# A later landing to wait for: the pause in each chunk of eleven indirect gathers, in a graph layer on one Trainium2 core

## The chip, the core and the metric

The program runs on one core of a Trainium2 chip. A core has a matrix engine (TensorE, PE in the profile, with its weight loads as PEld), VectorE (DVE), ScalarE (ACT), GpSimd (POOL), SyncE (SP), and 16 DMA engines that they share. The metric is the device time of one execution in microseconds: 3562.07 us, the median of three runs (3561.31 to 3562.54).

## The reference

The computation is one graph transformer layer on 3125 nodes of 256 features. The part that matters here is the relational graph network, which has three layers over the same 103125 edges:

```
def _rgcn_layer(x, W, root, bias, src, dst, seg):
    agg = jax.ops.segment_sum(x[src], seg, num_segments=N_REL * N_NODES)
    agg = agg.reshape(N_REL, N_NODES, -1)
    return jnp.einsum('rnd,rde->ne', agg, W) + x @ root + bias
seg = edge_type * N_NODES + dst          # 8 relations, edges sorted by dst
h = relu(layer 0), h = relu(layer 1), h = sigmoid(layer 2)
x = x + h + mix(layernorm(x))            # mix: linear attention, 4 heads of 32
x = x + ffn(layernorm(x))                # ffn: top 2 of 8 experts, 256 -> 1024 -> 256
```

`x[src]` is a gather of one row of 256 floats for each edge, in each of the three layers.

## The kernel before

**Tiles, chunks and spans.** The edges are cut into 806 tiles of 128. Eleven tiles are a chunk (CH = 11), three chunks a span (SPAN = 33 tiles), and there are 25 spans in a layer. The last span has 14 tiles, a chunk of eleven and one of three. So a layer has 74 chunks. SBUF has 33 slots for gathered tiles, and the slot of a tile is its place in its span. Slot 11a + j is tile j of chunk a.

**GpSimd** brings the rows in. For each chunk the function `span` (in the GpSimd block) first calls `ring` (L709). It waits until TensorE is through with the old tiles of these slots, and copies eleven columns of row numbers into `idx_ring`. Then come eleven indirect gathers (`gather`, L678). Each reads 128 rows of 256 floats (131072 bytes) from `rows_dram[l]` into one slot, and counts up that slot's own semaphore when it has landed. After tile j = 4 (`REST_AFTER = (4,)`) GpSimd waits for a landing before it issues tile 5; this is the line that the change touches. The helper `wait_apart` puts the wait on a nop of its own (L365), in front of the next gather. The first two chunks of layer 0 are gathered ahead of the loop without a pause (L672), and a chunk of three has no tile 4. In the last layer GpSimd also scatters two tiles of normalised rows for each span (`scatter`, L690), for the experts' part.

**TensorE** multiplies each gathered tile with a one-hot matrix of windows and relations (L1864 for the first 128 features, L1868 for the others, three tiles to a group). It waits for each slot's semaphore, and between tiles it does the node work of the span before (L1712, L1719), the attention, and in the last layer early experts (L1773, L1784). **VectorE** adds each group of three into the sums (L1459) and makes the one-hot matrices (L1381). **ScalarE** copies and applies the functions. **SyncE** issues the plain DMAs: weights, rows of the next layer, cleared rows, and in the last layer the early experts' weights.

The order on every engine is written out by hand. Nothing on the other four engines is altered.

Of the kernel before, what the change touches and what calls it, by code (L numbers as in the profile page):

```python
# [26 lines left out]
CH = 11  # L27
# [91 lines left out]
def gps_layer(nc, x, src, dst, etype, gw, groots, gbias, wqkv, wout, bout,  # L119
              Wr, br, ln_g, ln_b, W1, b1, W2, b2, out):  # L120
    ctx = ExitStack()
    with ctx:
# [217 lines left out]
        s_gath = [ctx.enter_context(nc.semaphore(f"gath{j}")) for j in range(SLOTS_G)]  # L340
# [15 lines left out]
        def wait(eng, s, v):  # L356

            if isinstance(v, int) and v <= 0:
                return
            eng.wait_ge(S[s] if isinstance(s, str) else s, v)  # L360

        def wait_apart(eng, s, v):

            wait(eng, s, v)
            eng.nop(nofuse=True)  # L365
# [48 lines left out]
        def is_int(v, n):  # L414
            return isinstance(v, int) and v == n
# [4 lines left out]
        def is_first(s):  # L420
            return is_int(s.m, 0)
# [4 lines left out]
        def chunks_of(s):  # L426

            return ((0, CH), (1, LAST_CHUNK)) if is_last(s) else ((0, CH), (1, CH), (2, CH))
# [6 lines left out]
        def gathered(l, slot, m):  # L435

            return ((NSPAN if slot < LAST_SPAN else NSPAN - 1) * l + m + 1) * 16
# [204 lines left out]
        def _(pool):  # L642
# [33 lines left out]
            for l in range(LAYERS):  # L676
                def gather(slot):
                    nc.gpsimd.indirect_dma_start(  # L678
                        out=gath[:, slot, :], out_offset=None, in_=rows_dram[l],
                        in_offset=bass.IndirectOffsetOnAxis(ap=idx_ring[:, slot:slot + 1], axis=0)).then_inc(s_gath[slot], 16)  # L680

                def scatter(t, b):

                    if is_int(t, 0):
                        pool.wait_ge(S["zero_st"], 16 * NT)
                    wait(pool, "scat_st", 16 * TOPK * t)
                    wait(pool, "xn2_made", t + 1)
                    wait_apart(pool, "routed", t + 1)
                    for c in range(TOPK):
                        nc.gpsimd.indirect_dma_start(out=xs_dram, out_offset=bass.IndirectOffsetOnAxis(ap=posc[b][:, c:c + 1], axis=0),  # L690
                                                     in_=xn2[b][c], in_offset=None).then_inc(S["scat_st"], 16)
# [3 lines left out]
                with pool.If(outside < 1):  # L695
                    wait(pool, "rows_st", 16 * (NT - 1) * l)

                    def ring(s, a, n):

                        used = -(-CH * (a + 1) // GT)  # L700
                        if is_first(s):
                            freed = GROUPS * (l - 1) + (SG * (NSPAN - 1) - (-CH // GT) if a == 0 else GROUPS) if l > 0 else 0
                        else:
                            freed = GROUPS * l + SG * (s.m - 1) + used
                        wait(pool, "group_mm", freed)
                        if l > 0 and is_first(s) and a == CPS - 1:
                            wait(pool, "miss_mm", l)
                        part = idx_part if l > 0 and is_first(s) and a == 0 else idx_i[:, bass.ds(CH * (CPS * s.m + a), n)]
                        nc.gpsimd.tensor_copy(idx_ring[:, CH * a:CH * a + n], part).then_inc(S["ix_ready"], 1)  # L709

                    def span(s):
                        for a, n in chunks_of(s):
                            if l == 0 and is_first(s) and a < AHEAD:
                                continue
                            ring(s, a, n)
                            if l > 0 and is_first(s) and a == 1:

                                wait(pool, "last_st", 16 * l)
                            wait(pool, "ix_ready", CHUNKS * l + CPS * s.m + a + 1)
                            pool.nop(nofuse=True)  # L720
                            for j in range(n):
                                gather(CH * a + j)
                                if j in REST_AFTER:
                                    wait_apart(pool, s_gath[CH * a + j - 4], gathered(l, CH * a + j - 4, s.m))
                        if final and not (is_int(s.m, 0) or is_int(s.m, 1)):
                            scatter(s.m - 2, s.par)

                    (last_spans if final else spans)(pool, span)
                    if final:
                        scatter(NT - 2, NT % 2)  # L730
                        scatter(NT - 1, 1 - NT % 2)
# [1340 lines left out]
```

## Time and profile before

| | us |
|---|---|
| median of the runs | 3562.07 |
| the profiled execution | 3557.07 |
| its span, first to last instruction | 3555.3 |
| GpSimd busy | 2479.1 (70%) |
| TensorE matmuls busy | 2895.4 (81%) |
| VectorE busy | 1199.7 (34%) |
| ScalarE busy | 399.6 (11%) |
| mean granted TensorE clock | 0.84 |

The profile has one row for each group of instructions of one source line, with its busy time, mean duration, and the idle time of the engine ahead of it. An idle time has a releaser, that is, the thing that came last before the instruction could start. "issue" there means that the profile shows nothing that was waited for. Layer 0 of the graph network lies at about 57 to 1100 us, layer 1 at 1100 to 2172 us, layer 2 at 2172 to 3303 us, and the rest is the experts' part.

### The profile page before, as it was taken

How to read it: one execution, taken by the hardware profiler on the slowest of the kernel's cores; microseconds unless marked ns; L12 is line 12 of the kernel's file. 1: busy time of each engine (PE TensorE's matmuls, PEld its weight loads, DVE VectorE, ACT ScalarE, POOL GpSimd, SP SyncE). 2: the span in 40 equal slices, each digit the busy share in tenths (PEclk: the TensorE clock that was granted, in tenths of full speed). 3: DMA queues.
4: the chain of work that ended last, by engine and by line, in shares of the span. 5: the costliest groups of instructions: out<-in, count | busy, mean ns of one | idle time of the engine just before them, and what ended most of it. 6: DMA issues, size and time to landing. Idle time of an engine off the chain costs nothing. (4 is left out here: it accounts for less than half of the span.)

```text
span 3555.3 us, 51934 instructions
## 1 busy us (share of the span) xinstructions
PE 2895.4 (81%) x16304; PEld 2538.6 (71%) x16304; DVE 1199.7 (34%) x2874; ACT 399.6 (11%) x1010; POOL 2479.1 (70%) x2784
## 2 busy tenths in 40 slices
PE   4777787877778888888888888777899989999885
PEld 3666676766666766767667667666788888888775
DVE  5222222222223322222222222433445444444313
ACT  1000000000000000000000000000222222222231
POOL 5777777777776777777777777777777777777243
PEclk7888888888877887777777778877899999999998
DMA  7444444444445333333333334333666666666775
GB/s 193 132 130 131 129 130 131 131 129 135 136 130 155 103 103 100 102 103 102 100 103 102 102 103 127 100 101 101 193 203 212 212 212 212 197 199 210 262 251 194
DMA packets 276981, 524.37 MB, mean 147 GB/s; under 512 B 60783, under 2 KB 180331, under 8 KB 276716
## 3 DMA queue, kind: packets, MB, share of 16 engines
q0 software_dynamic: 121152, 331.40, 31.4%
q1 hardware_dynamic: 154396, 190.17, 16.7%
q8 instruction: 53, 0.87, 0.1%
q10 hardware_dynamic: 1296, 1.24, 0.1%
q14 instruction: 84, 0.69, 0.1%
HBM read 458.71 MB, written 63.91 MB: 147 GB/s over the span
## 5 line engine op out<-in xcount | busy, mean ns | idle before, releaser
L678 POOL DMA_INDIRECT arena<-rows_dram,arena x2396 | 2280.9, 952 | 849.8 <-issue 673.7
L1864 PE MATMUL bank<-arena 128*128 128x128 f32 x4836 | 1117.5, 340 | 550.5 <-DMA arena<-rows_dram,arena 453.0
L1864 PEld LDWEIGHTS bank<-arena 128*128 128x128 f32 x4836 | 876.3, 229 | 767.2 <-DMA arena<-rows_dram,arena 459.4
L1459 DVE TENSOR_TENSOR arena<-arena,bank 128x256 f32 x807 | 340.0, 421 | 1806.8 <-PE bank L1868 1780.8
L1868 PE MATMUL bank<-arena 128*128 128x128 f32 x4836 | 820.0, 315 | 0.0
L1868 PEld LDWEIGHTS bank<-arena 128*128 128x128 f32 x4836 | 751.0, 231 | 1.7 <-issue 1.6
L1719 PE MATMUL bank<-arena 128*128 128x256 f32 x2400 | 603.7, 392 | 1.6 <-DVE zcol L1473 1.6
L1719 PEld LDWEIGHTS bank<-arena 128*128 128x128 f32 x2400 | 446.2, 199 | 50.8 <-issue 2.0
L1381 DVE TENSOR_TENSOR arena<-bank,arena 128x1408 f32<-128x1408 f32 x222 | 355.4, 1603 | 12.9 <-issue 11.4
L1773 PE MATMUL bank<-arena 128*128 128x128 f32 x1152 | 151.5, 288 | 0.0
L1773 PEld LDWEIGHTS bank<-arena 128*128 128x128 f32 x1152 | 148.0, 206 | 1.0
L880 ACT ACTIVATE arena<-bank 128x256 f32<-128x256 f32 x50 | 19.4, 387 | 1144.6 <-PE bank L1719 1144.6
L1362 DVE MEMSET arena<- 128x2048 f32 x73 | 128.8, 1765 | 27.6 <-issue 25.9
L1784 PE MATMUL bank<-arena 128*128 128x256 f32 x576 | 132.6, 383 | 4.5 <-ACT arena L914 4.4
L760 POOL DMA_INDIRECT ys_dram<-arena x56 | 54.5, 973 | 107.8 <-DMA arena<-xs_dram 54.8
L1784 PEld LDWEIGHTS bank<-arena 128*128 128x128 f32 x576 | 106.5, 190 | 20.8 <-issue 7.3
L914 ACT ACTIVATE arena<-bank,b1c 128x128 f32<-128x128 f32 x288 | 82.4, 368 | 328.2 <-PE bank L1773 327.8
L1712 PE MATMUL bank<-arena 128*128 128x256 f32 x300 | 105.6, 484 | 0.0
L690 POOL DMA_INDIRECT xs_dram<-arena x50 | 49.8, 995 | 61.8 <-DVE pending L1280 47.5
L1712 PEld LDWEIGHTS bank<-arena 128*128 128x128 f32 x300 | 61.5, 227 | 37.9 <-issue 31.2
L1650 PE MATMUL bank<-ident,arena 128*128 128x128 f32 x312 | 74.1, 327 | 13.6 <-DMA arena<-xs_dram 13.6
L1813 PEld LDWEIGHTS bank<-arena 128*128 128x128 f32 x640 | 75.2, 195 | 9.0 <-issue 8.6
(227 smaller groups left out, 1457.8 us busy)
## 6 DMA issues: line engine op xcount, KB each, us to landing
arena<-in_L_ffn_W_dram SPq DMA_DIRECT2D x112, 512.0 KB, 4.6
arena<-in_L_ffn_W_dram SPq DMA_DIRECT2D x44, 1024.0 KB, 8.0
arena<-rows_dram,arena POOLq DMA_INDIRECT x2418, 2.8
xs_dram<-zslot SPq DMA_DIRECT2D x25, 1224.0 KB, 5.9
arena<-xs_dram SPq DMA_DIRECT2D x56, 136.0 KB, 3.6
rows_dram<-arena SPq DMA_DIRECT2D x50, 128.0 KB, 2.9
arena<-in_L_gnn_weights_dram SPq DMA_DIRECT2D x6, 1024.0 KB, 11.4
arena<-ys_dram SPq DMA_DIRECT2D x8, 640.0 KB, 7.9
```

Source lines behind the costliest of these rows:

```text
L678: nc.gpsimd.indirect_dma_start(out=gath[:, slot, :], out_offset=None, in_=rows_dram[l], in_offset=bass.IndirectOffsetOnAxis(ap=idx_ring[:, ...
L914: m = nc.scalar.activation(hTe[:, h * HC // 2 + q, :], hid_bank(s, h)[:, q * P:(q + 1) * P], ACT.Gelu, bias=b1c[:, bass.ds(e, 1), h * HC / ...
L1362: nc.vector.memset(agg[:, :, :, at:at + P], 0.0).then_inc(S["agg_zero"], 1)
L1381: nc.vector.tensor_tensor(onehot[:, CH * half:CH * half + n, :], bank[IOTA_BANK][:, 0:WC].unsqueeze(1).to_broadcast([P, n, WC]), loc[:, ba ...
L1459: nc.vector.tensor_tensor(acc, acc, edge_bank(l, s, q)[:, 0:KD * WC].rearrange("p (k r n) -> p k r n", k=KD, r=REL), ALU.add).then_inc(S[" ...
L1712: nc.tensor.matmul(o, hT[0 if general else place_of(t, par) // P][:, k * P:(k + 1) * P], wroot[:, k, :], start=False, stop=False)
L1719: m = nc.tensor.matmul(o, agg[:, k, r, at:at + P], wrel[:, k, r * D:(r + 1) * D], start=False, stop=c == CALLS - 1)
L1773: m = nc.tensor.matmul(hid_bank(s, h)[:, q * P:(q + 1) * P], w1e[:, j, (h * HC // 2 + q) * P:(h * HC // 2 + q + 1) * P], xsT[c][:, j, :], ...
L1784: m = nc.tensor.matmul(o, hTe[:, q, :], w2e[:, q, :], start=q == 0, stop=q == HC - 1)
L1813: m = nc.tensor.matmul(o, w1s[c][:, k, q * P:(q + 1) * P], turned[:, k, :], start=k == 0, stop=k == KD - 1)
L1864: nc.tensor.matmul(edge_bank(l, s, q)[:, 0:WC], gath[:, slot, 0:P], onehot[:, slot, :], start=first, stop=last)
L1868: mm = nc.tensor.matmul(edge_bank(l, s, q)[:, WC:2 * WC], gath[:, v, P:2 * P], onehot[:, v, :], start=v == GT * q, stop=v == u)
```

## The change

GpSimd's pause after tile 4 of each chunk waited for the landing of tile 0 of that chunk. Now it waits for the landing of tile 3.

```
                             for j in range(n):
                                 gather(CH * a + j)
                                 if j in REST_AFTER:
-                                    wait_apart(pool, s_gath[CH * a + j - 4], gathered(l, CH * a + j - 4, s.m))
+                                    wait_apart(pool, s_gath[CH * a + j - 1], gathered(l, CH * a + j - 1, s.m))
```

No instruction is added, removed or moved; the wait stands at the same place with another semaphore. The rows below are GpSimd's at the first span of layer 1, of the kernel before: `gath0`, `gath11` and `gath22` are the semaphores of tile 0 of each of the three chunks.

```order
147 L709 COPY arena<-arena 128x11 [waits group_mm,rows_st]
148 L678 DMA arena<-rows_dram,arena 128x256 [waits ix_ready]
149 L678 DMA arena<-rows_dram,arena 128x256 x4
150 L678 DMA arena<-rows_dram,arena 128x256 [waits gath0]
151 L678 DMA arena<-rows_dram,arena 128x256 x5
```

And the same place in the changed kernel:

```order
147 L709 COPY arena<-arena 128x11 [waits group_mm,rows_st]
148 L678 DMA arena<-rows_dram,arena 128x256 [waits ix_ready]
149 L678 DMA arena<-rows_dram,arena 128x256 x4
150 L678 DMA arena<-rows_dram,arena 128x256 [waits gath3]
151 L678 DMA arena<-rows_dram,arena 128x256 x5
```

The sixth gather of the chunk now waits for the fourth, which was issued two places ahead of it, and not for the first, five places ahead. In the other chunks `gath14` and `gath25` stand for `gath11` and `gath22`.

## Rows read from the trace of the kernel before

**Rows 1.** The costliest groups: busy us, mean ns | idle before, releaser

```profile
L678 POOL DMA_INDIRECT arena<-rows_dram,arena x2396 | 2280.9, 952 | 849.8 <-issue 673.7
L1864 PE MATMUL bank<-arena 128*128 128x128 f32 x4836 | 1117.5, 340 | 550.5 <-DMA arena<-rows_dram,arena 453.0
```

**Rows 2.** GpSimd's waits over the whole span: us in total, times, longest

```profile
POOL arena L678 <- issue: 673.7, 2162, 2.8
POOL xs_dram L690 <- DVE pending L1280: 47.5, 3, 28.7
POOL arena L678 <- DMA arena<-rows_dram,arena: 6.5, 7, 1.7
```

**Rows 3.** GpSimd's timeline, one chunk of layer 0: start, duration, [idle before <-releaser]

```profile
1002.40 0.21 POOL L709 COPY arena<-arena 128x11 int32 x1
...
1007.15 0.95 POOL L678 DMA_INDIRECT arena<-rows_dram,arena  x1 [0.30 <-issue]
1008.40 0.95 POOL L678 DMA_INDIRECT arena<-rows_dram,arena  x1 [0.30 <-issue]
1009.66 0.95 POOL L678 DMA_INDIRECT arena<-rows_dram,arena  x1 [0.30 <-issue]
...
1016.88 0.20 POOL L709 COPY arena<-arena 128x11 int32 x1
```

**Rows 4.** The copies that open the chunks, by line: min/median/max ns, first and last start

```profile
L709 POOL COPY arena<-arena x220: 191/205/280, 57.4 to 3297.7; 128x11 int32 x87, 128x11 int32<-128x11 int32 x23
```

**Rows 5.** L678's landings, from its start, in 100:1220, 1220:2280, 2280:2600, 2600:2950, 2950:3300

```profile
DMA to landing us min/median/max: 2.7/2.8/9.8
...
DMA to landing us min/median/max: 2.6/2.8/6.9
...
DMA to landing us min/median/max: 2.7/2.8/8.2
...
DMA to landing us min/median/max: 2.6/3.8/8.1
...
DMA to landing us min/median/max: 2.7/4.5/8.3
```

**Rows 6.** GpSimd's timeline, one of the seven pauses that waited

```profile
2193.22 0.94 POOL L678 DMA_INDIRECT arena<-rows_dram,arena  x1 [0.30 <-issue]
2195.66 0.95 POOL L678 DMA_INDIRECT arena<-rows_dram,arena  x1 [1.49 <-DMA arena<-rows_dram,arena]
2196.91 0.95 POOL L678 DMA_INDIRECT arena<-rows_dram,arena  x1 [0.30 <-issue]
```

**Rows 7.** The chain that ended last, there and at another: start us, us, what

```profile
2188.19 6.71 DMA arena<-rows_dram,arena
...
2194.94 0.72 issue
...
3110.90 6.31 DMA arena<-rows_dram,arena
...
3117.25 0.72 issue
```

**Rows 8.** Stretches: length, busy PE, PEld, DVE, ACT, POOL, granted clock, DMA share, GB/s

```profile
150.00:500.00 350.00, 272.80 (x1488) 236.75 (x1488) 96.99 (x148) 18.92 (x64) 255.87 (x288) 0.83 0.44 131
1240.00:1600.00 360.00, 299.42 (x1427) 247.97 (x1426) 94.86 (x143) 10.40 (x32) 263.29 (x297) 0.76 0.35 102
2600.00:2950.00 350.00, 318.28 (x2120) 294.44 (x2121) 167.47 (x559) 84.13 (x188) 256.78 (x286) 0.95 0.64 204
```

**Rows 9.** TensorE's waits in 150:1090, then in 2600:3300

```profile
PE bank L1864 <- DMA arena<-rows_dram,arena: 201.3, 231, 4.4
...
PE bank L1864 <- DMA arena<-rows_dram,arena: 37.2, 33, 3.2
```

**Rows 10.** The chunks' copies on GpSimd's timeline in layer 2, first and last of 23

```profile
2598.81 0.20 POOL L709 COPY arena<-arena 128x11 int32 x1
...
2939.07 0.20 POOL L709 COPY arena<-arena 128x11 int32 x1
```

More of the change, by code:

```diff
@@ L723, in span @@
                                 if j in REST_AFTER:
-                                    wait_apart(pool, s_gath[CH * a + j - 4], gathered(l, CH * a + j - 4, s.m))
+                                    wait_apart(pool, s_gath[CH * a + j - 1], gathered(l, CH * a + j - 1, s.m))
                         if final and not (is_int(s.m, 0) or is_int(s.m, 1)):
```

## The prediction

> **What bounds the kernel now.** I read four views, in this order. The costliest groups come first [rows 1]. The gathers of L678 keep GpSimd busy for 2280.9 us in 2396 instructions, and GpSimd stands idle 849.8 us ahead of them. TensorE stands idle for 453.0 us until a gather has landed. So TensorE is the one that waits, although its busy share is the higher one.
>
> Then GpSimd's own waits [rows 2]. Nearly all that stands ahead of gathers is "issue": 673.7 us in 2162 pieces, some 0.31 us each, in which it waited for nothing. The pause after tile 4 ended last only 7 times, for 6.5 us together. It waits for a transfer started five gathers ago, which has nearly always landed. The longest wait for another engine, 28.7 us of 47.5, is for the scatters, behind the last gathers.
>
> The timeline of one chunk shows the pace [rows 3]. A gather takes 0.95 us, the next starts 0.30 us later, and nothing can be seen at the pause (between 1008.40 and 1009.66). A chunk takes 1016.88 - 1002.40 = 14.48 us. There are 220 such chunks in the loops [rows 4], and 220 x 14.48 is 3186 us of the 3555.3. This chain of GpSimd paces itself from its first copy at 57.4 to its last at 3297.7 us.
>
> Last, the stretches [rows 8] and TensorE's waits [rows 9]. In layer 0 TensorE waits 201.3 us of 940 for gathers. In the second half of layer 2 it is busy 318.28 of 350 us and waits only 37.2 of 700. It is near to being a bound there, but GpSimd still isn't waiting for it. Any time put into GpSimd's chain should therefore come out at the end.
>
> **How often the new wait counts.** A chunk of eleven has one pause and the last chunk of each layer has none: 220 - 3 = 217 pauses, 71 in layer 0, 73 in layer 1 and 73 in layer 2. None is removed, and no other instruction, DMA or queue is passed.
>
> **What one costs.** Count from the start of the fourth gather (tile 3). Without waiting, the sixth gather starts 1009.66 - 1007.15 = 2.51 us later [rows 3]. In the changed kernel it can start only after tile 3 has landed, and after GpSimd has started again.
>
> The landing: in layers 0 and 1 the median is 2.8 us from a gather's start [rows 5]. So the wait falls just beyond the 2.51 us, in the ordinary case and not in rare ones.
>
> The restart is what the rows of an ordinary chunk hide. Where a pause did wait, the first tile's gather started at 2188.19 and landed 6.71 us later, at 2194.90, and the held gather started at 2195.66 [rows 6, 7]. That is 0.76 us after the landing, of which 0.72 lie between the end of the nop and the gather. The other place gives 3110.90 + 6.31 = 3117.21 and 3117.25 + 0.72 = 3117.97, again 0.76 us [rows 7]. Between two gathers without a wait only 0.30 us of this is seen.
>
> One pause at the median landing: 2.8 + 0.76 - 2.51 = 1.05 us.
>
> The page "DMA: Bandwidth & Descriptors" of the Trainium skill (section "Anatomy of one DMA") puts a fixed 2.0 us or so on a GpSimd DMA, plus its bytes over 436 GB/s, and most of the fixed part on the wait for the last write's receipt. For 131072 bytes that would be 2.3 us by the page, and a pause would cost 0.55 us, some 119 us in all. The trace has 2.8 us for this very transfer and it is what I use.
>
> **The sum.** Layer 0: 71 x 1.05 = 75 us. Layer 1: 73 x 1.05 = 77 us. Layer 2 isn't uniform, as the experts' weights move beside the gathers and the DMA share goes from 0.44 and 0.35 to 0.64 [rows 8]. Its median landings are 2.8 us up to 2600, 3.8 to 2950 and 4.5 after that [rows 5]. Of its 73 pauses 23 fall in the second stretch (their copies run from 2598.81 to 2939.07, [rows 10]), 28 ahead of it and 22 behind it. With these landings they cost 28 x 1.05 = 29, 23 x 2.05 = 47 and 22 x 2.75 = 61 us, together 137 us. The lower bound is 73 x 1.05 = 77 us, if the collisions miss the fourth gather; the upper one 73 x 2.75 = 201 us, if all of layer 2 lands as its last stretch does. I take 120 us. It stays near the 137 of the rows, and a little below, since those medians hold all eleven tiles while the fourth has only three of its chunk ahead of it.
>
> Together 75 + 77 + 120 = 272 us. It lies on the path from end to end. Nothing hides it: GpSimd has no other work to do during a pause. What follows goes along: five or six gathers of the chunk, the copy of the next, and TensorE behind them. I give nothing back at the layers' ends: there GpSimd waits for rows that TensorE and ScalarE make from the last gathers, which come later by as much. Nor after the last gather, where the work is a chain of its own.
>
> The profiled execution took 3557.07 us; 3557.07 + 272 = 3829. The runs' median is 5 us above it, so on their scale 3562 + 272 = 3834 us, 7.6% more.
>
> **The rivals.**
>
> *The restart costs only what is seen between gathers.* If it is 0.30 us and not 0.76, a pause costs 0.59 us at the median landing, and the sum falls by 217 x 0.46 = 100 us to 172: 3734 us. For it speaks that a wait met in time costs nothing now. Against it are both rows at which a wait was not met. 5%.
>
> *TensorE takes the delay of layer 2.* If TensorE is the real pace there, GpSimd's pauses would fall into slack, and only layers 0 and 1 would pay: 3562 + 152 = 3714 us. For it speaks 318.28 busy of 350 [rows 8]. Against it: GpSimd would then have to wait ahead of its copies or gathers for TensorE, and it doesn't [rows 2]. 3%.
>
> *Layer 2 pays more.* The fourth gather lands in the thick of the weights each time, at the upper bound: 75 + 77 + 201 = 353 us, 3915 us. For it speaks that half of the landings after 2950 are over 4.5 us, up to 8.3; against it that the same transfers, stretched over a longer layer, lie less dense. 7%.
>
> *TensorE's clock falls and makes it the bound.* The granted clock is 0.76 in layer 1, a mix of 1.2 and 2.4 GHz. A TensorE that waits more may be granted less. Its 299.42 us at 0.76 would be 455 us at 1.2 GHz, against 360 us of GpSimd plus 25 pauses, 386 us. So this decides only when the mean grant falls below 299.42 x 0.76 / 386 = 0.59. With 1.2 GHz all through layers 0 and 1 it would cost about 95 us per 360 in layer 1 and 103 per 350 in layer 0, some 590 us over both, and with layer 2's 120 the time is 4272 us. TensorE stays well fed between the pauses, whose holes of about 1 us are shorter than its longest wait today, 4.4 us [rows 9]. 2%. The Trainium skill, on the page "TensorE: Matmul & The Clock Gate" (section "The HAM clock gate"), calls the throttled clock the default that activity lifts, which speaks for this rival as far as activity falls.
>
> *Faster: a drained queue makes the gathers behind the pause cheaper.* The place is the six gathers after each pause. If the 0.30 us between gathers comes from backlog, it could shrink once GpSimd has let transfers land. It decides from 1.05 / 6 = 0.175 us less each. At 0.10 instead of 0.30 us a chunk gains 1.20 and pays 1.05, so 217 x 0.15 = 33 us less: 3529 us. Against it: behind the pause that did wait, the next gather started after the same 0.30 us and took 0.95 [rows 6]. 2%.
>
> *The change does nothing.* If the pause were met in time anyway, it would be 3562 us. That needs landings under 1.75 us even with the restart, and the minimum is 2.6 [rows 5]. 1%.
>
> **How the numbers follow.** The forecast, GpSimd's chain longer by 272 us, has 80%, the rivals 5, 3, 7, 2, 2 and 1%. Its own range comes from layer 2 at 77 us (229 in all, 3791) and at 165, about halfway from my value to the upper bound (317, 3879). The low rivals at 3714 and 3734 and the high one at 3915 stay outside with most of their weight; I give 3785 to 3885. A difference under 0.2%, 7 us, is what a measurement of this kernel hardly tells from none. Faster by more than that has 2%, within it 1%, slower 97%.
>
> **What would show it.** In the profile after, GpSimd's idle time ahead of L678 that a gather's landing ended should go from 7 cases to about 217, for the idle gap of 0.30 plus the cost: some 1.35 us each in layers 0 and 1, more in layer 2, so 330 to 350 us in total. A chunk in layers 0 and 1 should take 14.48 + 1.05 = 15.5 us. GpSimd's busy time and the gathers' mean of 952 ns should not move, and TensorE should wait more for gathers. The restart is right if a landing and the held gather still stand 0.76 us apart. The forecast is wrong if a chunk takes about 15.1 us (the restart), if GpSimd begins to wait ahead of its copies for TensorE (the clock, or TensorE as the pace), if the gaps behind the pause are below 0.30 us, or if layer 2 grows by far more or less than 120 us.

## The result and the profile after

The changed kernel takes 3851.99 us, the median of eight runs (3847.73 to 3858.71). The kernel before, timed beside it, takes 3561.5 us. The ratio is 1.0819, 95% interval 1.0807 to 1.0831: slower by 8.2%, or 290.5 us. 3834 us was predicted, with 3785 to 3885 as the range.

| us | before | after |
|---|---|---|
| profiled execution | 3557.07 | 3856.98 |
| span | 3555.3 | 3855.2 |
| GpSimd busy | 2479.1 | 2483.3 |
| TensorE matmuls busy | 2895.4 | 3056.9 |
| mean granted TensorE clock | 0.84 | 0.80 |

The profiled pair differs by 299.9 us, as the one execution lies 4 us under its median and the other 5 us above. Sums over the trace are held against these 299.9 us.

The costliest groups of the changed kernel, in the columns of [rows 1]:

```profile
L678 POOL DMA_INDIRECT arena<-rows_dram,arena x2396 | 2285.7, 954 | 1142.4 <-issue 617.5
L1864 PE MATMUL bank<-arena 128*128 128x128 f32 x4836 | 1202.0, 357 | 689.3 <-DMA arena<-rows_dram,arena 618.0
```

The gathers themselves cost what they did, 954 ns against 952. All of the growth is idle time ahead of them: 1142.4 - 849.8 = 292.6 us. TensorE waits 165 us longer for gathers than in [rows 1]. Its busy time is up by 161.5 us without more work, at a lower granted clock; the sums below account for the total without it.

GpSimd's waits in the whole changed kernel, then the waits for landings in layer 0 (60 to 1170 us), layer 1 (1170 to 2325) and layer 2 (2325 to 3601). The columns are total us, times, longest:

```profile
POOL arena L678 <- issue: 617.5, 1950, 3.3
POOL arena L678 <- DMA arena<-rows_dram,arena: 353.7, 214, 5.5
POOL arena L678 <- POOL arena L709: 166.0, 215, 0.8
POOL xs_dram L690 <- DVE pending L1280: 46.7, 3, 28.3
...
POOL arena L678 <- DMA arena<-rows_dram,arena: 97.7, 70, 2.6
...
POOL arena L678 <- DMA arena<-rows_dram,arena: 97.2, 72, 4.5
...
POOL arena L678 <- DMA arena<-rows_dram,arena: 158.7, 72, 5.5
```

The pause that waited 7 times [rows 2] now waits 214 times. The other three of the 217 places waited too: the view counts them as "issue", with 3.31 us (gather at 884.20), 3.33 us (1928.39) and 1.60 us (2810.83). Take 0.30 us off each, the gap that stands between any two gathers, and the pauses cost 97.7 - 21.0 = 76.7 us in layer 0, 97.2 - 21.6 = 75.6 in layer 1 and 158.7 - 21.6 = 137.1 in layer 2. Together that is 289.4 us. The three others add 7.3 us. By the same reckoning the 217 pauses of the kernel before had 6.7 us, so the pauses grew by 290 us. There is no row in which GpSimd begins to wait for TensorE, and the waits ahead of the scatters are the same as before.

GpSimd's timeline of one chunk in layer 0 of the changed kernel, to be held against [rows 3]:

```profile
1000.08 0.20 POOL L709 COPY arena<-arena 128x11 int32 x1
...
1004.83 0.95 POOL L678 DMA_INDIRECT arena<-rows_dram,arena  x1 [0.30 <-issue]
1006.09 0.94 POOL L678 DMA_INDIRECT arena<-rows_dram,arena  x1 [0.30 <-issue]
1008.35 0.95 POOL L678 DMA_INDIRECT arena<-rows_dram,arena  x1 [1.31 <-DMA arena<-rows_dram,arena]
1009.60 0.94 POOL L678 DMA_INDIRECT arena<-rows_dram,arena  x1 [0.30 <-issue]
...
1015.55 0.21 POOL L709 COPY arena<-arena 128x11 int32 x1
```

The gap ahead of the sixth gather is 1.31 us and not 0.30. This gather starts 3.52 us after the fourth, where it was 2.51. All other gaps are as they were, those right behind the pause too, and the chunk takes 15.47 us instead of 14.48.

The restart can be read where the chain that ended last runs through a pause, here in layer 2 of the changed kernel (start us, us, what):

```profile
3106.91 6.94 DMA arena<-rows_dram,arena
3113.85 0.02 issue
3113.87 0.02 POOLq L365
3113.89 0.72 issue
3114.61 0.95 POOL arena L678
```

The landing at 3113.85, the nop of the pause, and 0.72 us in which nothing is seen before the gather starts: 0.76 us in all, the same as in [rows 7]. Over all 217 pauses of this trace the time from the awaited landing to the held gather is 0.74 to 0.78 us in 208, 0.85 to 0.86 in six, 1.08 in one, and 2.74 and 2.76 in the two that waited 3.3 us. The same two places wait some 2 us longer than their neighbours in the kernels below that wait for tile 2 or tile 4, too; why is open.

### The profile page after: what moved, and what is told of

The parts are those of the page before. It is cut to its first block and busy times, and to the rows that moved or that the text cites. A ratio compares the mean times of both kernels' runs of the same rounds, so it can differ in the third digit from the quotient of the medians.

```text
span 3855.2 us, 51934 instructions
## 1 busy us (share of the span) xinstructions
PE 3056.9 (79%) x16304; PEld 2662.3 (69%) x16304; DVE 1201.1 (31%) x2874; ACT 400.8 (10%) x1010; POOL 2483.3 (64%) x2784
## 5 line engine op out<-in xcount | busy, mean ns | idle before, releaser
L678 POOL DMA_INDIRECT arena<-rows_dram,arena x2396 | 2285.7, 954 | 1142.4 <-issue 617.5
L1864 PE MATMUL bank<-arena 128*128 128x128 f32 x4836 | 1202.0, 357 | 689.3 <-DMA arena<-rows_dram,arena 618.0
L1864 PEld LDWEIGHTS bank<-arena 128*128 128x128 f32 x4836 | 931.0, 241 | 939.8 <-DMA arena<-rows_dram,arena 627.2
L1868 PE MATMUL bank<-arena 128*128 128x128 f32 x4836 | 873.2, 330 | 0.0
L1868 PEld LDWEIGHTS bank<-arena 128*128 128x128 f32 x4836 | 803.1, 245 | 1.6 <-issue 1.4
L1719 PE MATMUL bank<-arena 128*128 128x256 f32 x2400 | 605.2, 392 | 1.6 <-DVE zcol L1473 1.6
L1719 PEld LDWEIGHTS bank<-arena 128*128 128x128 f32 x2400 | 446.6, 199 | 50.9 <-issue 2.0
L1773 PE MATMUL bank<-arena 128*128 128x128 f32 x1152 | 148.0, 284 | 0.0
L1773 PEld LDWEIGHTS bank<-arena 128*128 128x128 f32 x1152 | 144.6, 202 | 1.3 <-issue 0.4
L1784 PE MATMUL bank<-arena 128*128 128x256 f32 x576 | 138.2, 395 | 3.4 <-ACT arena L914 3.3
L1784 PEld LDWEIGHTS bank<-arena 128*128 128x128 f32 x576 | 110.6, 197 | 21.1 <-issue 5.6
L1712 PE MATMUL bank<-arena 128*128 128x256 f32 x300 | 107.5, 491 | 0.0
L1712 PEld LDWEIGHTS bank<-arena 128*128 128x128 f32 x300 | 62.8, 232 | 39.6 <-issue 32.6
L1813 PEld LDWEIGHTS bank<-arena 128*128 128x128 f32 x640 | 76.2, 197 | 8.7 <-issue 8.1
```

The lines of the kernel that those rows point to most:

```text
L678: nc.gpsimd.indirect_dma_start(out=gath[:, slot, :], out_offset=None, in_=rows_dram[l], in_offset=bass.IndirectOffsetOnAxis(ap=idx_ring[:, ...
L1712: nc.tensor.matmul(o, hT[0 if general else place_of(t, par) // P][:, k * P:(k + 1) * P], wroot[:, k, :], start=False, stop=False)
L1719: m = nc.tensor.matmul(o, agg[:, k, r, at:at + P], wrel[:, k, r * D:(r + 1) * D], start=False, stop=c == CALLS - 1)
L1773: m = nc.tensor.matmul(hid_bank(s, h)[:, q * P:(q + 1) * P], w1e[:, j, (h * HC // 2 + q) * P:(h * HC // 2 + q + 1) * P], xsT[c][:, j, :], ...
L1784: m = nc.tensor.matmul(o, hTe[:, q, :], w2e[:, q, :], start=q == 0, stop=q == HC - 1)
L1813: m = nc.tensor.matmul(o, w1s[c][:, k, q * P:(q + 1) * P], turned[:, k, :], start=k == 0, stop=k == KD - 1)
```

## Experiments

All are changes of the kernel before. In the first four only the pause differs; `W` stands for the line with `wait_apart`.

**How young the awaited gather is: tile 2 and tile 4.**

```
-  wait_apart(pool, s_gath[CH * a + j - 4], gathered(l, CH * a + j - 4, s.m))
+  wait_apart(pool, s_gath[CH * a + j - 2], gathered(l, CH * a + j - 2, s.m))   # wait_tile2
+  wait_apart(pool, s_gath[CH * a + j - 0], gathered(l, CH * a + j - 0, s.m))   # wait_tile4
```

> The pause waits for tile 2, three gathers back, so the sixth gather would start 3.76 us after tile 2's without a wait. Theory (a pause costs landing + 0.76 us of restart, less the time that already lies between the two gathers): 2.8 + 0.76 = 3.56 us is under 3.76, so most pauses are met in time and cost nothing; only landings above 3.0 us cost, mostly in layer 2: 15 to 60 us over the kernel before, 3577 to 3622 us. Rival (waiting for a younger gather drains the queue, and the loss grows evenly with how young it is): two thirds of the 290 us measured for tile 3, 3755 us.

> The pause waits for tile 4, the gather just issued; without a wait the sixth would start 1.25 us after it. Theory: 2.8 + 0.76 - 1.25 = 2.31 us for each of 144 pauses in layers 0 and 1, 333 us, and in layer 2 the 134 us measured for tile 3 plus 73 x 1.25 = 225 us: 558 us over the kernel before, 4120 us. Rival (an even loss by age, a third more than tile 3's 290): 3948 us.

Measured: tile 2 takes 3634.23 us (3617.89 to 3666.41) against 3555.08 for the kernel before beside it, ratio 1.0234 (1.0169 to 1.0299). Tile 4 takes 4097.48 us, ratio 1.1528 (1.1508 to 1.1548). So against waiting for tile 0, waiting for tile 2, 3 or 4 costs 79, 290 or 542 us. It is no even loss by age: the rival's 3755 and 3948 us are both missed, one from above and one from below. Tile 4 was expected at 4120 us and falls 16 us short of the 558 us more; layer 2 has 217 us by the trace, where 225 were expected. The loss begins where landing plus restart exceeds the time that lies between anyway, and it begins without a jump: in the tile 2 kernel a pause whose gather landed after 3.00 us paid nothing, and one whose gather landed after 3.08 us paid 0.09 us, the held gather again 0.76 us behind the landing.

For tile 2 that time is 3.76 us against 3.56 at the median landing. GpSimd's waits for landings show it, for layer 0, layer 1 and layer 2 (from 2240 us on; one more waited just before) of the tile 2 kernel (total us, times, longest):

```profile
POOL arena L678 <- DMA arena<-rows_dram,arena: 26.5, 19, 3.7
...
POOL arena L678 <- DMA arena<-rows_dram,arena: 3.5, 1, 3.5
...
POOL arena L678 <- DMA arena<-rows_dram,arena: 69.5, 26, 4.4
```

In layer 1, where hardly anything moves beside the gathers, one pause of 73 waited. In layers 0 and 2, where SyncE clears rows and loads experts' weights, 19 and 26 did. No run takes those transfers away, so that they cause it is read from where the waits lie and not shown by itself. The expected 15 to 60 us were too few, and its four runs spread over 48 us where the runs of the other six kernels here spread over 8 to 13. This pause pays for late landings only, which would explain the spread if they change from run to run; only one of the four was profiled.

For tile 4, this is the pause in layer 0 (GpSimd's timeline):

```profile
1005.93 0.95 POOL L678 DMA_INDIRECT arena<-rows_dram,arena  x1 [0.30 <-issue]
1009.42 0.94 POOL L678 DMA_INDIRECT arena<-rows_dram,arena  x1 [2.54 <-DMA arena<-rows_dram,arena]
1010.67 0.95 POOL L678 DMA_INDIRECT arena<-rows_dram,arena  x1 [0.30 <-issue]
```

The held gather starts 3.49 us after the one awaited, as it did 3.52 us after tile 3 in the changed kernel. What differs is how much of it GpSimd had used for other gathers. Even behind this pause, which waits for the youngest gather, the next gap is 0.30 us and the gather 0.94: here a drained queue makes nothing faster.

**No pause.** `W` and its condition are left out.

> No pause in any chunk. Theory (a pause met in time is free): 7 waited for 6.5 us in all, so within 10 us of the kernel before, 3552 to 3562 us. Rival (the pause keeps the queue from filling up): the landings or the gaps between gathers grow and it is slower than before, over 3580 us.

Measured: 3549.76 us against 3555.08, ratio 0.9984 (0.9974 to 0.9993), 0.16% less. The pause as it stood cost some 5 us, near the 5.7 us that its pauses had beyond the usual gap of 0.305 us; the seven of [rows 2] are 4.4 of these. It protected nothing that can be measured here: the rival of a queue that fills up falls.

**Layer by layer.** The changed wait in layers 0 and 1, the old one in layer 2:

```
+  back = 4 if final else 1
+  wait_apart(pool, s_gath[CH * a + j - back], gathered(l, CH * a + j - back, s.m))
```

> The pause waits for tile 3 in layers 0 and 1 and for tile 0 in layer 2, as before. Theory (GpSimd's chain is the pace in every layer, each layer pays for itself): 144 x 1.05 = 151 us to 160 us over the kernel before, 3712 to 3722 us; the changed kernel's rest, some 134 us, belongs to layer 2. Rival (TensorE's lower clock or a shifted start of layer 2 costs beside the pauses): over 3735 us. Rival (layer 2 pays less than its pauses and layers 0 and 1 more): also over 3735 us, with chunks of layers 0 and 1 longer than 15.5 us.

Measured: 3717.09 us, ratio 1.0455 (1.0438 to 1.0473), that is 162 us over the kernel before, where 151 to 160 were expected. The whole change costs 290.5, so layer 2 accounts for about 128 us, near the 137 of the trace. TensorE is busy 91% of the second half of layer 2 [rows 8] and still does not swallow GpSimd's delay. Both rivals, which wanted over 3735 us, fall.

**One pause elsewhere, and two pauses.** The pause waits for the tile before the last one issued, as in the changed kernel:

```
-REST_AFTER = (4,)
+REST_AFTER = (9,)       # at_tile9
+REST_AFTER = (4, 8)     # two_pauses
```

> One pause in each chunk as in the changed kernel, but after tile 9, for the landing of tile 8. Theory (the place in the chunk makes no difference where landings don't): chunks of 15.5 us in layers 0 and 1, as measured for the changed kernel, and about the same time, 3852 us, up to 30 us more where layer 2's later tiles land later. Rival (what counts is that the copy and its restart follow the pause closely: the pause's wait overlaps with the wait that the chunk's opening has anyway): chunks under 15.2 us and a time under 3790 us.

> Two pauses in each chunk, after tiles 4 and 8, each for the landing of the tile before the last one issued (3 and 7). Theory (GpSimd's chain is the pace and each pause pays landing + 0.76 - 2.51 us by itself): in layers 0 and 1 a chunk takes 14.48 + 2 x 1.05 = 16.6 us, in layer 2 the second pause meets landings that were longer there, 3 to 4 us on the mean, and pays 130 to 170 us: 580 to 620 us over the kernel before, about 4140 us. Rival (the second pause finds a queue that the first has emptied and is cheaper, or TensorE has become the pace in between): under 4080 or, if GpSimd begins to wait for TensorE ahead of its copies, over 4200 us.

Measured: after tile 9, 3864.88 us, ratio 1.0874 (1.0856 to 1.0893) to 3551.61 us. With two pauses, 4108.65 us, ratio 1.1565 (1.1545 to 1.1584). GpSimd's timeline, first of the one after tile 9, then of a whole chunk with two:

```profile
1016.66 0.95 POOL L678 DMA_INDIRECT arena<-rows_dram,arena  x1 [0.30 <-issue]
1018.97 0.95 POOL L678 DMA_INDIRECT arena<-rows_dram,arena  x1 [1.36 <-DMA arena<-rows_dram,arena]
1019.92 0.20 POOL L709 COPY arena<-arena 128x11 int32 x1
1020.87 0.97 POOL L678 DMA_INDIRECT arena<-rows_dram,arena  x1 [0.75 <-POOL arena L709]
```

```profile
1001.62 0.20 POOL L709 COPY arena<-arena 128x11 int32 x1
...
1009.87 0.94 POOL L678 DMA_INDIRECT arena<-rows_dram,arena  x1 [1.33 <-DMA arena<-rows_dram,arena]
1011.12 0.94 POOL L678 DMA_INDIRECT arena<-rows_dram,arena  x1 [0.30 <-issue]
...
1015.90 0.94 POOL L678 DMA_INDIRECT arena<-rows_dram,arena  x1 [1.33 <-DMA arena<-rows_dram,arena]
...
1018.10 0.20 POOL L709 COPY arena<-arena 128x11 int32 x1
```

A pause directly ahead of the chunk's end doesn't overlap with the 0.75 us ahead of the next first gather; both are paid, and the chunk between the two copies at 1004.40 and 1019.92 takes 15.52 us. The 23 us that this kernel takes beyond the changed one lie in layer 2, where 72 of its waits cost 161 us beyond 0.30 each, against 137: the ninth gather lands later there than the fourth. In the whole of this kernel the view puts 28 pauses, 51.9 us, down to TensorE's L1868. They are waits for landings all the same: in 27 of them the held gather starts 0.74 to 0.77 us after the awaited landing, as elsewhere, and in one 2.71. Two pauses are paid one by one, 1.33 us of gap each in a chunk of 16.48 us. The 557 us that two pauses cost are 24 us short of twice 290.5 and below the 580 to 620 expected; the time lies between the rivals' 4080 and 4200 us. GpSimd's waits for landings in layer 2 of that kernel are 280.0 us in 144 pauses, 1.94 each, against 2.20 in the changed kernel. So in layer 2 a pause is somewhat cheaper when there are two; why wasn't tested.

**The restart at another place: a kernel faster than both.** In the kernel before, 0.75 us stand ahead of each chunk's first gather, as in the timeline just shown. They follow a copy that has only just been made, and for which the gather waits. If they are the same restart, a copy made early should save them:

```
...
                         for a, n in chunks:
-                            ring(s, a, n)
+                            if a not in copied:
+                                ring(s, a, n)
...
                                 gather(CH * a + j)
-                                if j in REST_AFTER:
-                                    wait_apart(pool, s_gath[CH * a + j - 4], gathered(l, CH * a + j - 4, s.m))
+                                if j == 7 and a + 1 < len(chunks):
+                                    ring(s, *chunks[a + 1])
+                                    copied.add(a + 1)
+                                elif j == 7 and not is_last(s):
+                                    ring(Span(s.m + 1, s.i, 1 - s.par), 0, CH)
```

> No pause, and the copy of the next chunk's row numbers is issued behind tile 7's gather instead of ahead of the next chunk's first one. Theory (a restart of GpSimd costs 0.76 us wherever a wait isn't yet met when it comes up, and 0.30 where it is): the first gather of each chunk no longer waits for a copy just made, and gains 0.45 us, 214 x 0.45 = 96 us in all, chunks of 14.0 us: about 3454 us. Rival (the 0.75 us ahead of a chunk's first gather belong to the copy itself and move with it): chunks stay at 14.4 us and the time at that of the kernel without a pause, 3550 us. Rival (TensorE is the pace in layer 2, as it is busy 91% there): only layers 0 and 1 gain, 64 us, about 3486 us.

Measured: 3415.4 us (3405.91 to 3417.21), ratio 0.9604 (0.9586 to 0.9621): 4.0% faster than the kernel before. GpSimd's timeline of one chunk's length in layer 0:

```profile
1010.45 0.95 POOL L678 DMA_INDIRECT arena<-rows_dram,arena  x1 [0.30 <-issue]
1011.39 0.21 POOL L709 COPY arena<-arena 128x11 int32<-128x11 int32 x1
1011.77 0.97 POOL L678 DMA_INDIRECT arena<-rows_dram,arena  x1 [0.16 <-POOL arena L709]
...
1014.29 0.95 POOL L678 DMA_INDIRECT arena<-rows_dram,arena  x1 [0.30 <-issue]
1015.54 0.95 POOL L678 DMA_INDIRECT arena<-rows_dram,arena  x1 [0.30 <-issue]
1016.79 0.95 POOL L678 DMA_INDIRECT arena<-rows_dram,arena  x1 [0.30 <-issue]
...
1025.25 0.20 POOL L709 COPY arena<-arena 128x11 int32<-128x11 int32 x1
```

And its wait behind the copies over the whole span of that kernel, in the columns of [rows 2]:

```profile
POOL arena L678 <- POOL arena L709: 37.2, 218, 0.8
```

The gathers three to five places behind the copy are 0.30 us apart, and one of them is the next chunk's first: its wait has been met. Behind the copy itself the gap is 0.16 us, less than the usual 0.30. The likely reading is that a gather which doesn't depend on the copy is being prepared while the copy runs; that wasn't tested by itself. So the opening of a chunk fell from 0.20 + 0.75 to 0.21 + 0.16 us beside the 0.30 of any gap, 0.58 us less. Expected were 0.45, as I had counted the copy's own 0.20 us in full; with its short gap it adds only 0.07. 218 x 0.58 = 126 us, and some 5 us for the pause left out, give 131 of the 136 measured. Layers 0 and 1 alone would have given 144 x 0.58 = 84 us beside the 5. The rivals fall: the 0.75 us did not move with the copy, and layer 2 is not held by TensorE, though that is now busy 324.20 of 350 us in a stretch of it (columns of [rows 8]):

```profile
2500.00:2850.00 350.00, 324.20 (x2221) 302.61 (x2221) 176.34 (x569) 87.17 (x196) 268.97 (x301) 0.97 0.69 218
```

So the 0.75 us go once the copy is early enough. That they are the same thing as the 0.76 us behind a landing is argued from the equal size.

## The prediction, point by point

**The bound.** Right. GpSimd's chain is the pace: what is put into it (290, 542 and 557 us) or taken out of it (136 us) appears in the time, also in layer 2.

**The count.** Right: all 217 pauses waited, 214 of them counted as such. Of the 220 copies three open a chunk of three tiles, so the 3186 us reckoned with 220 full chunks were some 30 us too many. Nothing else rests on it.

**The price of one.** Right: 1.05 us from 2.8 + 0.76 - 2.51. The traced chunk has 1.01 us. The restart of 0.76 us, read at two unusual places, was the step on which most hung: with 0.30 us the time would have been 3734 us. Tile 3 and tile 4 show it again, with the held gather 3.52 and 3.49 us after the awaited one. GpSimd's waits for landings were to be 330 to 350 us in total and are 353.7, the excess coming from layer 2.

**Layers 0 and 1.** 75 and 77 us were predicted, the pauses cost 76.7 and 75.6.

**Layer 2.** This term was mis-sized. I took 120 us where the medians of the three stretches gave 137, on the argument that the fourth gather has fewer ahead of it and lands earlier. The measured cost is 137.1 us. These 17 us are nearly all that was missing in 272 against 289.4. The correction downwards was a guess without a row behind it; that the ninth gather pays more than the fourth (161 us against 137) bears out its argument, but not its size.

That the medians gave just 137 is luck. The trace of the kernel before holds the landing of no fourth gather, so [rows 5] speak of other tiles. GpSimd's waits for landings at the same 28, 23 and 22 pauses in the changed kernel (2331 to 2802, to 3206 and to 3601 us):

```profile
POOL arena L678 <- DMA arena<-rows_dram,arena: 49.8, 28, 5.5
...
POOL arena L678 <- DMA arena<-rows_dram,arena: 53.6, 22, 5.5
...
POOL arena L678 <- DMA arena<-rows_dram,arena: 55.3, 22, 4.2
```

Beyond 0.30 us each, and with 1.3 us for the pause at 2810.83, they cost 41, 48 and 49 us, where the medians had given 29, 47 and 61. The errors cancel. Over the layer the fourth gather lands after 2.83 us at the median and 3.62 us on the mean: 39 of the 73 pauses paid under 1.2 us, the others up to 5.2. The price of a pause holds on the mean, 73 x (3.62 + 0.76 - 2.51) = 137 us; at the median landing the layer would have cost 79 us. Where landings are so uneven, a sum needs their mean.

**What else grew.** GpSimd's idle time ahead of L678 grew by 292.6 us, 2 to 3 more than the pauses did, and the gathers' busy time by 2285.7 - 2280.9 = 4.8 us. That is 297.4 of the 299.9 us between the two profiled executions; 2.5 us stay unexplained.

**The rivals.** The clock did fall, from 0.84 to 0.80 in the mean. In layer 1, from 1240 to 1600 us, it fell from the 0.76 of [rows 8] to 0.74:

```profile
1240.00:1600.00 360.00, 293.73 (x1391) 245.39 (x1390) 95.09 (x148) 10.40 (x32) 245.47 (x277) 0.74 0.33 96
```

It stays far above the 0.59 from which TensorE would have become the pace. The page of the Trainium skill on "TensorE: Matmul & The Clock Gate" says, in the section "The HAM clock gate", that activity lifts the throttle, and the direction here agrees with it: over the same stretch TensorE was busy 293.73 us after, and 299.42 before. Nothing went over to TensorE in layer 2 (the layer experiment), nothing was won by a drained queue (the gap behind the tile 4 pause), and the pause did not stay free. By the fixed part and rate on the Trainium skill's page "DMA: Bandwidth & Descriptors" (section "Anatomy of one DMA") the change was estimated at 119 us. The runs do not agree with that; landings of 2.8 us do give what was measured in layers 0 and 1.

## What to carry to other kernels

Where one engine's stream of issues is the pace, a wait in it costs nothing while it is met early enough. Early enough means a restart (here 0.76 us) ahead of the held operation's turn; what comes later than that is paid in full. So reckon from the awaited operation's start to the held one's: landing plus restart, against the time that lies between anyway. Look for such a gap elsewhere in the stream: a small operation whose result the next issue needs cost as much here, and can be issued a few places earlier.

## What the runs showed of the hardware

A wait on GpSimd that has been met by the time it comes up costs nothing beside an indirect DMA: the gap stays at 0.30 us with and without the nop. Where it has not, the next indirect DMA starts 0.76 us after the landing (0.74 to 0.78 in 208 of 217 pauses), 0.72 of it behind the nop. A landing must therefore be in 0.76 us ahead of the gather's turn to cost nothing. Of a gather behind a copy that it doesn't depend on, only 0.16 us can be seen. I had not expected the copy to be hidden so far.

The landings of late gathers depend on what they meet. Where experts' weights move, waiting for tile 2, which nearly always suffices in layer 1 (one wait in 73), missed 27 times in 73.
